# Two sequences of the last pair, one feed-forward each, in the local stages of a stacked attention kernel

### Which function is being tuned?

```python
x = x + attn_a(layernorm(x))
x = x + ffn(layernorm(x))
x = x + attn_b(layernorm(x))
x = x + ffn(layernorm(x))

def _layer(x, wqkv, qs, ksc, wo, lg, lb, w1, b1, w2, b2):
    h = shift_token(x)
    q, k, v = jnp.split(h @ wqkv, 3, axis=-1)
    q = l2norm(q) * qs
    k = l2norm(k) * ksc
    q, k = rotary_xpos(q, k)
    o = local_attention(q, k, v)          # 8 heads of 64, window of 64 tokens
    x = x + o @ wo
    h = shift_token(x)
    h = (h - mu) / jnp.sqrt(var + 1e-05) * lg + lb
    a, g = jnp.split(h @ w1 + b1, 2, axis=-1)      # 341 features each
    x = x + (a * gelu(g)) @ w2 + b2
    return x
for l in range(2):
    x = _layer(x, ...)
```

### What was edited?

For the last pair (`TAIL`) the feed-forward is done for each sequence alone, 256 columns wide, by new functions `tail_...` with semaphores and PSUM banks of their own. Those of the first sequence (at 0) are called inside step `LAST`, among the last parts of the attention of the second; those of the second (at 1) follow. Steps `LAST + 1` and `LAST + 2` of the loops go, with most of their `keep_clock` products; two of one product each are in the new order. On ScalarE the order is now GELU of the first sequence, Square of the second, a load of the table of Ln and Exp, Ln and Exp, and GELU again. On VectorE the statistics of the pair before the last in the l stage move behind the last gates. The old functions (`centre`, `variance`, `widen`, `narrow`, `squared`, `deviation`, `gelu`, `normed`, `gate`, `update`) stop at pair `TAIL - 1`. Nothing else of the kernel differs.

```diff
@@ -918,13 +919,12 @@
 
         in_bank = lambda b: SC + b if b < 2 else PT
 
-        def wide_bank(m, part, c):
-
-            if m < LAST - 1:
-                return FF
-            return (QK + 1, ONE, FF)[c] if part == 0 else (SC, SC + 1, QK)[c]
-
-        narrow_bank = lambda m, at: FF if m < LAST - 1 else (PV, SC)[at]
+        TAIL = LAST - 1
+        DEVIATION, SPREAD = (QK, FF), (ONE, SC + 1)
+        GELU = ((SC, SC + 1, ONE), (ONE, PV, SC + 1))
+        GATE = ((QK + 1, QK, SC), (QK, SC, FF))
+        OUT = (QK + 1, QK + 1)
+        half_of = lambda at: slice(at * T, (at + 1) * T)
 
...
 
+                def tail_centre(at):
+
+                    pe.wait_ge(s["y_attn"], 2 * TAIL + at + 1)
+                    if at == 0:
+                        pe.wait_ge(s["rot"], TPB * JOBS)
+                    else:
+                        pe.wait_ge(s["y_new"], 2 * TAIL)
+                    pe.matmul(ps[:, DEVIATION[at], 0:T], w.centre[:], yT[:, seq(2 * TAIL + at), 0:T], start=True, stop=True)\
+                        .then_inc(s["tail_centred"], 1)
+
+                def tail_variance(at):
+
+                    pe.wait_ge(s["tail_sq"], at + 1)
+                    if at == 0:
+                        pe.wait_ge(s["kT"], TPB * JOBS)
+                    else:
+                        pe.wait_ge(s["tail_gelu"], 2)
+                    pe.matmul(ps[:, SPREAD[at], 0:T], w.mean_of[:], dev[:, half_of(at)], start=True, stop=True).then_inc(s["tail_var"], 1)
+
+                def tail_widen(at, part, c):
+
+                    pe.wait_ge(s["tail_hn"], at + 1)
+                    if part == 1 and at == 0:
+                        pe.wait_ge(s["exps"], 2 * TPB * JOBS)
+                    if part == 1 and at == 1 and c == 0:
+                        pe.wait_ge(s["tail_gelu"], HIDT)
+                    if part == 0 and at == 0 and c == 2:
+                        pe.wait_ge(s["tail_gelu"], 1)
+                    if part == 0 and at == 1 and c < 2:
+                        pe.wait_ge(s["tail_gated"], 2 + c)
+                    lo, k, bank = HID * part + P * c, CHUNKS[c], (GATE, GELU)[part][at][c]
+                    pe.matmul(ps[0:k, bank, 0:T], w.w1_l[:, DEPTH - 1, lo:lo + k], hn[:, half_of(at)], start=True, stop=True)\
+                        .then_inc(s["tail_wide"], 1)
+
+                def tail_narrow(at):
+
+                    pe.wait_ge(s["tail_gated"], HIDT * (at + 1))
+                    if at == 1:
+                        pe.wait_ge(s["y_new"], 2 * TAIL + 1)
+                    for c in range(HIDT):
+                        k = CHUNKS[c]
+                        ins = pe.matmul(ps[:, OUT[at], 0:T], w.w2_l[0:k, DEPTH - 1, c, :], gT[0:k, c, at, 1:T + 1],
+                                        start=(c == 0), stop=(c == HIDT - 1))
+                    ins.then_inc(s["tail_w2"], 1)
+
...
-                    pe.wait_ge(s["ln_var"], min(m + 2, LAST))
+                    pe.wait_ge(s["ln_var"], min(m + 2, TAIL))
                     if m > first_out:
                         pe.wait_ge(s["x_done"], m - first_out)
...
-                for t in range(LAST + 3):
+                for t in range(LAST + 1):
...
                     project(job(t, 0), 0)
                     if t == 0:
                         turn_in(1)
...
                     if t == 0 and prepare:
                         small_products()
                     turn_probs(job(t - 1, 1), 1, 0)
+                    if t == LAST:
+                        tail_centre(0)
                     project(job(t, 1), 1)
                     turn_probs(job(t - 1, 1), 1, 1)
+                    if t == LAST:
+                        tail_variance(0)
                     turn_keys(job(t, 0), 1)
                     weigh(job(t - 1, 1), 0)
                     project_values(job(t, 0), 1)
                     scores(job(t, 0), 1)
                     weigh(job(t - 1, 1), 1)
+                    if t == LAST:
+                        tail_widen(0, 1, 0)
+                        tail_widen(0, 1, 1)
                     narrow(t - 2, 1)
-                    if t == LAST + 1:
-                        keep_clock(pe, w, ps[:, ONE, :], 1)
                     project_out(job(t - 1, 1))
+                    if t == LAST:
+                        tail_widen(0, 1, 2)
+                        for c in range(HIDT):
+                            tail_widen(0, 0, c)
+                        keep_clock(pe, w, ps[:, PT, :], 1)
+                        tail_centre(1)
+                        keep_clock(pe, w, ps[:, PT, :], 1)
+                        tail_variance(1)
+                        turn_back(TAIL - 1)
+                        tail_narrow(0)
+                        for part in (1, 0):
+                            for c in range(HIDT):
+                                tail_widen(1, part, c)
+                        tail_narrow(1)
+                        turn_back(TAIL)
...
+                def tail_squared(at):
+
+                    act.wait_ge(s["tail_centred"], at + 1)
+                    if at == 0:
+                        act.wait_ge(s["hn"], TAIL)
+                    nc.scalar.activation(dev[:, half_of(at)], ps[:, DEVIATION[at], 0:T], ACT.Square).then_inc(s["tail_sq"], 1)
+
+                def tail_deviation(at):
+
+                    act.wait_ge(s["tail_var"], at + 1)
+                    half = dev[:, half_of(at)]
+                    nc.scalar.activation(half, ps[:, SPREAD[at], 0:T], ACT.Ln, bias=w.eps_t[:, 0:1]).then_inc(s["tail_ln"], 1)
+                    act.wait_ge(s["tail_ln"], at + 1)
+                    nc.scalar.activation(half, half, ACT.Exp, scale=-0.5).then_inc(s["tail_rstd"], 1)
+
+                def tail_gelu(at, c):
+
+                    k = CHUNKS[c]
+                    act.wait_ge(s["tail_wide"], 2 * HIDT * at + c + 1)
+                    if at == 0:
+                        act.wait_ge(s["gated"], HIDT * (TAIL - 1) + c + 1)
+                    nc.scalar.activation(gel[0:k, c, half_of(at)], ps[0:k, GELU[at][c], 0:T], ACT.Gelu,
+                                         bias=w.b1_l[0:k, DEPTH - 1, 1, c:c + 1]).then_inc(s["tail_gelu"], 1)
+
...
+                for t in range(LAST + 1):
...
+                    if t == LAST:
+                        tail_squared(0)
+                        tail_deviation(0)
                     weighed(job(t - 1, 1), 0)
                     squares(job(t, 1), 1)
                     inverse_norms(job(t, 1), 0)
                     weighed(job(t - 1, 1), 1)
+                for at in range(2):
+                    if at == 1:
+                        tail_squared(1)
+                        nc.scalar.preload_act_table_set("natural_log_exp_and_others")
+                        tail_deviation(1)
+                    for c in range(HIDT):
+                        tail_gelu(at, c)
                 if prepare:
                     nc.scalar.activation(w.mix_b[:, 0:NQ // 2, :, :], w.angr[:], ACT.Sin).then_inc(s["trig"], 1)
                     nc.scalar.preload_act_table_set("natural_log_exp_and_others")
...
+
+                def tail_normed(at):
+
+                    dve.wait_ge(s["tail_rstd"], at + 1)
+                    if at == 0:
+                        dve.wait_ge(s["wide"], 2 * HIDT * TAIL)
+                    half = half_of(at)
+                    nc.vector.scalar_tensor_tensor(out=hn[:, half], in0=ps[:, DEVIATION[at], 0:T], scalar=w.ln_g[:, DEPTH - 1:DEPTH],
+                                                   in1=dev[:, half], op0=ALU.mult, op1=ALU.mult).then_inc(s["tail_hn"], 1)
+
+                def tail_gate(at, c):
+
+                    k = CHUNKS[c]
+                    dve.wait_ge(s["tail_wide"], 2 * HIDT * at + HIDT + c + 1)
+                    dve.wait_ge(s["tail_gelu"], HIDT * at + c + 1)
+                    if at == 0 and c == 0:
+                        dve.wait_ge(s["w2"], 2 * TAIL)
+                    nc.vector.scalar_tensor_tensor(out=gT[0:k, c, at, 1:T + 1], in0=ps[0:k, GATE[at][c], 0:T],
+                                                   scalar=w.b1_l[0:k, DEPTH - 1, 0, c:c + 1], in1=gel[0:k, c, half_of(at)],
+                                                   op0=ALU.add, op1=ALU.mult).then_inc(s["tail_gated"], 1)
+
+                def tail_update(at):
+
+                    dve.wait_ge(s["tail_w2"], at + 1)
+                    dve.wait_ge(s["y_bias"], 2 * TAIL + at + 1)
+                    if at == 0:
+                        dve.wait_ge(s["back"], TAIL - first_out)
+                    nc.vector.tensor_tensor(yfin[:, at, :], ps[:, OUT[at], 0:T], yb[:, at, 0:T], ALU.add).then_inc(s["y_new"], 1)
 
...
                     nc.vector.tensor_tensor(x, x, ps[:, PT, :].rearrange("p (t d) -> p t d", d=D), ALU.add).then_inc(s["x_done"], 1)
+                    if m < TAIL - 1:
+                        statistics(m)
+
+                def statistics(m):
                     if not finish:
+                        b = 2 * TPB * (m - first_out)
```

(55 more changed lines are left out.)

### What did one profiled run look like?

How to read it: one execution, slowest core, us unless ns; L and a number is a source line. 1 busy time by engine, 2 the same in 40 slices (tenths; PEclk the granted TensorE clock), 3 DMA queues, 4 the chain that set the end, 5 groups by cost and what they waited for, 6 DMA issues and landing times. The chain is left out here.

```text
span 2346.9 us, 51495 instructions
## 1 busy us (share of the span) xinstructions
PE 2225.1 (95%) x18434; PEld 1311.0 (56%) x18434; DVE 1811.2 (77%) x4295; ACT 1527.4 (65%) x3710; POOL 1335.6 (57%) x1128
## 2 busy tenths in 40 slices
PE   5999999999889999999999889998899999999997
PEld 3665666666545566565655534433556566565664
DVE  5788887877668888888888625565888888888884
ACT  4666666666547766767666557773676766766764
POOL 4665665666456666667776500002666676677673
PEclk8999999999999999999999999999999999999999
DMA  5000000000000000000000000000000000000000
GB/s 150 1 1 1 1 1 1 1 1 2 1 1 1 2 1 2 1 2 2 2 2 1 2 1 1 1 1 1 1 2 1 2 2 1 2 6 10 6 6 14
DMA packets 14527, 14.16 MB, mean 6 GB/s; under 512 B 3210, under 2 KB 12100, under 8 KB 14276
## 3 DMA queue, kind: packets, MB, share of 16 engines
q1 hardware_dynamic: 13172, 9.76, 1.5%
q10 hardware_dynamic: 1104, 1.11, 0.2%
HBM read 8.77 MB, written 2.10 MB: 5 GB/s over the span
## 5 line engine op out<-in xcount | busy, mean ns | idle before, releaser
L588 ACT ACTIVATE a_ex<-a_sc,a_neg_max 128x256 f32<-128x256 f32 x512 | 256.1, 503 | 150.9 <-DVE a_neg_max L679 150.8
L865 POOL TENSOR_TENSOR a_pr<-a_ex,a_inv 128x512 f32<-128x512 f32 x256 | 261.2, 1042 | 99.2 <-DVE a_inv L690 99.2
L1670 POOL TENSOR_TENSOR l_pr<-l_pr,l_inv 128x512 f32<-128x512 f32 x128 | 132.6, 1042 | 150.9 <-DVE l_inv L1502 150.8
L1670 POOL TENSOR_TENSOR m_pr<-m_pr,m_inv 128x512 f32<-128x512 f32 x128 | 132.6, 1042 | 137.9 <-DVE m_inv L1502 137.7
L679 DVE CUSTOM_DVE_ANT_0 a_sc<-a_ps,bias_a 128x256 f32<-128x256 f32 x512 | 193.0, 414 | 0.2
L848 POOL TENSOR_TENSOR a_qk<-a_r 128x512 f32<-128x512 f32 x80 | 102.4, 1280 | 138.0 <-DVE a_r L654 137.9
L1638 POOL TENSOR_TENSOR m_qk<-m_r 128x1024 f32<-128x1024 f32 x64 | 151.0, 2359 | 49.1 <-PE m_ps L1012 28.9
L1638 POOL TENSOR_TENSOR l_qk<-l_r 128x1024 f32<-128x1024 f32 x64 | 151.0, 2359 | 48.6 <-PE l_ps L1012 29.2
L1939 ACT ACTIVATE b_hidden<-b_ps,b_b 128x1024 f32<-128x1024 f32 x128 | 141.1, 1112 | 30.4 <-PE b_ps L1812 29.7
L1321 ACT ACTIVATE l_pr<-l_ps,l_neg_max 128x128 f32<-128x128 f32 x512 | 144.5, 378 | 12.7 <-DVE l_neg_max L1493 12.4
L443 PE MATMUL a_ps<-a_kT,a_qT 64*128 64x256 f32 x1024 | 147.1, 406 | 4.1 <-DVE a_neg_max L679 3.3
(11 more groups left out here) (278 smaller groups left out, 5844.3 us busy)
## 6 DMA issues: line engine op xcount, KB each, us to landing
out<-x SPq DMA_DIRECT2D x8, 256.0 KB, 2.3
wqkv_l<-in_L_ffn_wqkv SPq DMA_DIRECT2D x1, 1536.0 KB, 8.3
w_l<-in_L_ffn_w SPq DMA_DIRECT2D x1, 682.0 KB, 9.8
wqkv_a<-in_L_attn_a_Wq ACTq DMA_DIRECT2D x1, 512.0 KB, 7.5
wo_a<-in_L_attn_a_Wo SPq DMA_DIRECT2D x4, 128.0 KB, 6.6
rot_l<-const_rope_l SPq DMA_DIRECT2D x2, 256.0 KB, 8.1
wo_l<-in_L_ffn_wo SPq DMA_DIRECT2D x1, 512.0 KB, 9.4
x<-in_L_attn_a_x ACTq DMA_DIRECT2D x1, 256.0 KB, 3.8
```

What stands on the lines that cost most here:

```text
L588: nc.scalar.activation(ex[:, i % 2, k, e, :], sc[:, i % 2, k, e, :], ACT.Exp, bias=neg_max[:, i % 2, k, e:e + 1], scale=-1.0, accum_out=to ...
L865: nc.gpsimd.tensor_tensor(pr[:, u % 4], ex[:, i % 2, k], inv[:, i % 2, k, :].unsqueeze(2).broadcast_to((P, 2, T)), ALU.mult).then_inc(s["p ...
L1670: nc.gpsimd.tensor_tensor(pr[:, n % 2, e], pr[:, n % 2, e], inv[:, n % 2, e, :].unsqueeze(2).broadcast_to((P, 4, P)), ALU.mult).then_inc(s ...
```

### How fast was the old version?

| what | value |
|---|---|
| median of three runs (lowest to highest) | 2347.32 us (2347.12 to 2348.94) |
| the profiled execution: time, span | 2348.74 us, 2346.9 us |
| granted TensorE clock, mean of the span | 0.991 |
| PE busy | 2225.1 us (95%) |
| DVE busy | 1811.2 us (77%) |
| ACT busy | 1527.4 us (65%) |
| POOL busy | 1335.6 us (57%) |

### What happened to the run time?

The edit hardly moved the run time (-0.37%).

The changed kernel took 2339.35 us (median of 7 runs, 2338.51 to 2340.86), the kernel before 2348.36 us beside it (median of 7, 2346.55 to 2350.91). The ratio is 0.9963 with a 95% interval of 0.9952 to 0.9975: 9.0 us less by the medians, 5.9 to 11.3 us less by the interval (1 minus the bounds, times 2348.36). The profiled execution took 2340.54 us, span 2338.8 us, mean granted clock 0.990.

The account below looks back on a forecast made before the run. It took the local stages' ends as latency-bound, 19.8 us each with operations waiting on one another. Savings of 5.7 us in m and 5.5 us in l, together 11.2 us, gave 2336.1 us, range 2333.5 to 2341.

Parts of the forecast that it names:

- a fall of the clock in the tails: Both local-stage ends: short waits halve PE's clock, costing 8 us a stage against 5.6 gained, about 2352 us; slower: chance 0.03.
- The step on the added work: Before the last output projection: variance product (0.43 us) and two widening products (0.87 us) make the last residual about 1.3 us later.
- The step that summed the path behind it: End of m stage: from the last residual, done near 2325.7, to the sum into x at 2338.1, 5.7 us earlier.
- Ln, Exp and normalising: Tail of m, after the table load: some 1.25 us, from 2330.1 to 2331.4.
- the widening and gates: Tail of m, last sequence: six widening products of 0.43 us and the last gate, done at 2334.7.
- the chain of narrowing, update, transposes and sum: End of m tail: narrowing 1.56 us, update 0.42, transposes back 0.6, sum into x 0.69, to 2338.1.
- the forecast's 5.7 and 5.5 us: Forecast gains at the two stage ends: 5.7 us in m, another 5.5 us in l, together 11.2 us.
- its first sentence: Whole kernel: only the two ends of the local stages change; no cost was put on the stage behind.
- The table load: ScalarE in the m tail, after centring and Square: now lies on the path, 1.28 us, to 2330.1.

### Why was the prediction right, and where its steps missed?

The forecast was 11.2 us less, 2336.1 us in a range of 2333.5 to 2341 us. Measured were 2339.35 us against 2348.36 us for the kernel before: 9.0 us less, 5.9 to 11.3 by the interval. The direction and the range held; the gain was some 2 us smaller than forecast.

**The main cause of the gain: the tail of each local stage is 5.24 us shorter.** From the residual sum of the last pair's first sequence to the last sum into x the kernel before took 28.25 us in each stage and the changed kernel 23.01 us, in two profiled executions to 0.01 us. Of this, 3.0 us are the overlap: a kernel that takes the sequences one by one behind the attention, with TensorE's clock held by filler products, took 26.01 us for that stretch. The other 2.24 us come with the rest: fewer clock-keeping products on the path, half-width operations on it, and against these an extra table load. The kernel before without the four products on its path took 25.55 us, 2.70 us less. One of 0.86 us is still on the path of the one-by-one kernel with its 26.01 us, so by these figures some 1.8 us are the products and some 0.4 us the half-width operations less the table load, an estimate. Products and waits overlap, so the shares depend on the order in which one takes them: three products put back into the changed kernel cost only 1.0 us.

**The overlap also keeps TensorE's clock.** Without it and without fillers, TensorE waited 0.47 and 1.53 us in the first sequence's norm, twelve widening passes then took 4.44 us instead of 2.86 at a granted clock of 0.66, and the kernel took 2348.03 us, the time of the kernel before (ratio 1.0004, 0.9995 to 1.0012). Going sequence by sequence alone, even with fewer clock-keeping products on the path, thus brought nothing. In the changed kernel the same norm runs beside the attention, and the clock was 1.00 through both tails. The forecast had named a fall of the clock in the tails as the way to a slower kernel; it did not come, since the waits are covered. The Trainium skill, TensorE: Matmul & The Clock Gate, Part 1, says that recent activity sets the array's clock and that the point of change varies from run to run. The runs agree: the tails, with few waits, ran at 2.4 GHz, each fall read here came after waits of TensorE, and after nearly the same idle time at the barrier (2.74 us before, 2.76 us after) the fall came some 9 us into the next stage before and within 2 us of its start after.

**The step on the added work was right.** The forecast had the last residual 1.3 us later, from one variance and two widening products of the first sequence. From the residual of the first sequence to that of the second it was 8.44 us before and 9.74 us after: 1.30 us.

**The step that summed the path behind it was 0.46 us short a stage.** Counted from the start of the last residual, the forecast had the four widening products and the clock-keeping one done after 2.4 us, the Square after 3.5, the table load after 4.8, the normalised sequence after 6.1, the last gate after 9.4 and x after 12.8 us. Measured in the m stage were 2.70, 3.55, 4.85, 6.31, 9.74 and 13.26 us. The terms mis-sized were mainly Ln, Exp and normalising (1.3 us forecast, 1.46 us from the end of the load to that of the normalising), the widening and gates (3.3 against 3.43 us) and the chain of narrowing, update, transposes and sum (3.4 against 3.52 us): each sum leaves out the hand-over from one operation to the next, 0.02 to 0.05 us each time, and the transposes took 0.66 us where 0.6 us was put. With the forecast's 5.7 and 5.5 us against 5.24 and 5.24 this is 0.7 us.

**The step that failed is its first sentence, that only the two ends of the local stages change.** It put the stage behind at nothing, without a reason. The stage behind the l stage opens with twelve clock-keeping passes, and its first transposes wait for them. They took 5.39 us before and 7.08 us after, at a granted clock down to 0.50, and this stretch with all up to the tail of m gave back 1.73 us, all of it in the stage's first 17.5 us. The changed kernel did the same in a second execution. With two products issued behind the last transposes and one of 256 columns in each of two waits before them, the idle time at the barrier fell from 2.76 to 1.04 us and the twelve passes took 5.39 us; this kernel took 2338.38 us (ratio 0.9961, 0.9948 to 0.9973). The one-by-one kernel with the same fillers also had 1.04 us and 5.39 us. So the loss in the passes comes with the idle time of TensorE at the barrier; in the whole kernel time, 0.7 us less by the medians than the changed kernel beside it, the gain of filling it is within the noise. The last term is 0.27 us more from the last sum into x to the end of the span (3.37 against 3.10 us), whose cause was not looked for. The sum is -5.24 - 5.24 + 1.73 + 0.27 = -8.5 us, near the measured medians of 9.0 and, in a second comparison, 8.4 us.

**What stays open:** why the kernel before kept the clock through the twelve passes. It too had 2.74 us of idle time, and putting three clock-keeping products back into the changed kernel's path, one of them ahead of the last transposes, did not bring 5.39 us back (7.08 us). It did not keep the clock for long: from 1382 to 1384 us it was 0.50, a fall that the kernel with its idle time filled did not have. The kernel before was profiled once, so its 5.39 us may hold for that execution only, and the size of 1.73 us is not shown to be constant. That there is a price is borne out by the mean granted clock of the executions for which it is listed: it was 0.993 in 17 of 37 of the kernel before, in none of 12 of the changed kernel (0.990 to 0.992) and in 3 of 5 with the idle time filled.

The time from the start to the tail of l differs by up to 2.4 us among the eight profiled executions (1339.80 to 1342.23 us), where all kernels do the same work. Matmul by matmul they draw apart in the first 60 us and between 660 and 700 us, which are also the stretches ahead of the tails where the clock is below 1.00. The changed kernel was at 0.74 from 40 to 60 us in one execution and at 0.83 in the other, and the second reached the tail of l 1.61 us sooner.

**The table load** was rightly put on the path with 1.28 us: Square ended, the load ran 2325.74 to 2327.02, and Ln began at 2327.04. The Trainium skill, ScalarE: Activation LUTs, What ACT_TABLE_LOAD costs, puts a switch at about 1283 ns for the load and about 1380 ns more for a drain. The load agrees; the drain is not in this trace, where 0.02 us follow the load. By the page each tail would be an estimated 1.38 us longer; the measurement decides.

### What carries over to other kernels?

At the end of a stage, where one long chain of small operations has nothing to run beside, look for the part of it that is ready earlier and thread it into the waits of the stage before: here that gave 3.0 us of path a stage, and it kept the engine warm without fillers. Splitting a batch only to halve the operations gave nothing until the waits it opened were filled, and little then (an estimated 0.4 us a stage). Most of what the kernel gained without the overlap came from taking clock-keeping products off the path. Count TensorE's idle time up to and across the next barrier too: what a shorter tail saves can come back as a low clock at the start of the next stage, and filler products that run while the others finish cost nothing.

### What did the runs show of the hardware?

- The granted clock is 1.00 or falls to 0.50, and a stage of unchanged instructions can start at either: its first twelve passes took 5.39 us in three kernels, 7.08 us in three (the changed one twice), and 8.28 us in one.
- Twelve passes ran at full clock after 2.74 us of idle TensorE in one execution (the kernel before, whose clock fell some 9 us later) and in part or mostly at half clock after 2.74 to 2.76 us in five executions of four kernels; with 1.04 us they ran at full clock in both kernels that had it.
- A clock-keeping product of 0.86 us in a chain costs less than it takes where the chain waits for another engine behind it: among the widening products one added its 0.86 us, ahead of the last transposes one added 0.01 us; four taken out of the kernel before gave 2.70 us.
- Where one operation of 512 columns became one of 256, the time was not halved on ScalarE and VectorE: Ln 0.69 to 0.47 us, the gate's form 0.75 to 0.48 us.
